# Message pass of a graph network: another order of the engines' steps, gathers and scatters in rows of four, and a row bound on scatters

**Trace summary.** One profiled execution on the slowest core, in us unless ns is written; L12 is line 12 of the kernel. 1 busy time (PEld: TensorE's weight loads), 2 busy tenths in 40 slices (PEclk: granted clock), 3 DMA queues, 4 the chain that ended last, 5 costly groups with the idle time before them and its releaser, 6 DMA issues. The chain is left out here.

```text
span 2753.6 us, 54162 instructions
## 1 busy us (share of the span) xinstructions
PE 2163.6 (79%) x16219; PEld 1883.9 (68%) x16219; DVE 2027.6 (74%) x6854; ACT 1540.1 (56%) x3284; POOL 1797.2 (65%) x1381
## 2 busy tenths in 40 slices
PE   3777999999588898888891656477777777758997
PEld 3667999999577798888881555444444454436775
DVE  5887888888333586676763888667777777757999
ACT  4997666666233354444442788544444444426887
POOL 7771777776577188888876777658888888860000
PEclk9999999999799999999995898889888988889999
DMA  7995555555299644444435999857777777758998
GB/s 222 318 316 167 113 113 113 114 113 118 26 341 358 212 89 83 85 87 83 90 55 167 410 417 417 335 173 207 210 196 202 203 202 201 200 116 345 406 406 340
DMA packets 297971, 576.18 MB, mean 209 GB/s; under 512 B 65872, under 2 KB 147344, under 8 KB 297872
## 3 DMA queue, kind: packets, MB, share of 16 engines
q1 hardware_dynamic: 188112, 485.01, 49.2%
q0 software_dynamic: 109760, 90.00, 20.7%
HBM read 368.35 MB, written 206.50 MB: 209 GB/s over the span
## 5 line engine op out<-in xcount | busy, mean ns | idle before, releaser
L1060 POOL DMA_INDIRECT s<-E_summed,c_scat x392 | 640.4, 1634 | 248.0 <-issue 101.8
L1288 PE MATMUL ps<-c_w,E_masked 128*128 128x128 f32 x6272 | 720.7, 276 | 2.3 <-DVE E_masked L1091 2.2
L1288 PEld LDWEIGHTS ps<-c_w,E_masked 128*128 128x128 f32 x6272 | 712.1, 193 | 3.1 <-DVE E_masked L1091 3.1
L1091 DVE SCALAR_TENSOR_TENSOR E_masked<-E_type_row,E_hT 128x512 f32<-128x512 int32 x784 | 484.1, 689 | 76.6 <-ACT E_hT L1208 64.8
L369 POOL DMA_INDIRECT gathered<-s,c_src x392 | 418.4, 1067 | 171.8 <-issue 117.9
L1422 POOL DMA_INDIRECT s<-E_summed,c_scat x196 | 322.2, 1644 | 92.1 <-issue 57.9
L1411 POOL DMA_INDIRECT E_ends<-h,c_near x196 | 224.3, 1145 | 74.9 <-issue 57.9
L1642 PE MATMUL ps<-E_same,E_normal 128*128 128x512 f32 (+3 forms) x392 | 167.8, 591 | 125.8 <-DVE E_normal L1504 125.8
L1642 PEld LDWEIGHTS ps<-E_same,E_normal 128*128 128x128 f32 x392 | 95.7, 255 | 224.9 <-DVE E_normal L1504 133.0
L369 POOL DMA_INDIRECT gathered<-in_x,c_src x196 | 189.7, 968 | 90.6 <-issue 58.8
L575 PE MATMUL ps<-c_sl,N_hT 128*128 128x128 f32 x1568 | 196.3, 279 | 24.8 <-DVE N_out L410 21.1
(11 more groups left out here) (134 smaller groups left out, 4388.6 us busy)
## 6 DMA issues: line engine op xcount, KB each, us to landing
s<-N_out SPq DMA_DIRECT2D x147, 512.0 KB, 8.2
N_xin<-in_x SPq DMA_DIRECT2D x98, 512.0 KB, 10.0
N_sin<-s SPq DMA_DIRECT2D x98, 512.0 KB, 6.7
E_dst_row<-in_dst_line SPq DMA_DIRECT2D x147, 256.0 KB, 4.5
E_type_row<-in_type SPq DMA_DIRECT2D x98, 256.0 KB, 3.5
N_xin<-s SPq DMA_DIRECT2D x49, 512.0 KB, 6.5
h<-N_h SPq DMA_DIRECT2D x49, 512.0 KB, 7.6
E_base<-s SPq DMA_DIRECT2D x49, 512.0 KB, 3.9
```

The source lines that it names most:

```text
L1060: pool.indirect_dma_start(s, bass.IndirectOffsetOnAxis(ap=c["scat"][:, k:k + 1], axis=0), summed[:, g % 2, t * D:(t + 1) * D], None, compu ...
L1091: nc.vector.scalar_tensor_tensor(out=masked[:, u % 2, r, :], in0=type_row[:, u, :], scalar=float(r), in1=hT[:, u % 2, :], op0=ALU.is_equal ...
L1288: ins = nc.tensor.matmul(ps[:, 2 + u % 2, t * D:(t + 1) * D], masked[:, u % 2, r, t * P:(t + 1) * P], w[:, r, :], start=(r == 0 and t == 0 ...
```

**Timings so far.**

- median of 3 runs: 2747.8 us (2746.51 to 2755.78)
- profiled execution: 2755.38 us, span 2753.6 us
- PE / PEld busy: 79% / 68%
- DVE / ACT / POOL busy: 74% / 56% / 65%
- message pass E3: about 1790 to 2480 us of the span
- second relational pass E2: about 1060 to 1480 us of the span

**Computes.**

```python
h = relu(layernorm(x))
# two relational layers (edge type picks one of 8 weights)
xt = einsum('nd,rde->rne', x, W); msg = xt[rel, src]
agg = segment_sum(msg, dst, 50000); x = relu(agg + x @ SW + b)
# x = x + result, h = relu(layernorm(x)), then the message layer:
edge_input = concatenate([x[src], x[dst], edge_attr])      # 128 + 128 + 64
h = relu(edge_input @ eW1 + eb1)
msg = layer_norm(relu(h @ eW2 + eb2), eg, ebeta)
node_agg = segment_sum(msg, dst, 50000)
upd = relu(concatenate([x, node_agg]) @ nW1 + nb1) @ nW2 + nb2
out = x_residual + layer_norm(x + upd, ng, nbeta)
```

**Change tried.** In E3 TensorE's order becomes hidden layer of i, turning of i+1, message layer of i, merge of i-1, out layer of i-1; ScalarE and VectorE are reordered to fit. GpSimd gathers four groups ahead of its loop and then issues four gathers and four scatters in a row. All scatters (E1, E2, E3) get a bound of the last node's row, above which an index is skipped without an error; the DRAM tables lose their spare rows, and the set-up its zeroing of them.

```diff
--- before.py
+++ after.py
@@ -41,7 +41,6 @@
 DUMP = NODES
 WINDOW = 4
 PAD_DST = DUMP + WINDOW * P
-ROWS_S = 50640
 NT = 8
 GN = NT * P
 GROUPS_N = 49
@@ -52,12 +51,10 @@
 UNROLL = 4
 assert GROUPS_E == GROUPS_N == 49
 LOOP_END = 11
-DUMP_FOLD = 5
 SETUP_AHEAD = 4
 N0_AHEAD = 40
 N1_AHEAD = 28
 N2_AHEAD = 49
-assert (ROWS_S - NODES) == P * DUMP_FOLD and PAD_DST < ROWS_S
 
 
 def sweep(eng, step):
@@ -221,7 +218,6 @@
         keep(name, [P, TILES_E], I32)
     for name in ("dstf", "dump_less_dst", "dump"):
         keep(name, [P, TILES_E])
-    keep("zeros", [P, D])
     return c
 
 
@@ -252,7 +248,6 @@
     src, dst, near, dstf, dump_less_dst, dump = (
         c[k] for k in ("src", "dst", "near", "dstf", "dump_less_dst", "dump"))
     bias_parts = [c["nb2_parts"], c["eb2_parts"]]
-    zeros = c["zeros"]
     loaded, pool_done, dve_done = sem("loaded"), sem("pool_done"), sem("dve_done")
 
     c["weights_loaded"], c["weights_all"] = sem("weights_loaded"), 16 * len(loads)
@@ -264,23 +259,17 @@
             for out, in_ in first_loads:
                 sp.dma_start(out, in_).then_inc(loaded, 16)
 
-            sp.wait_ge(dve_done, 1)
-            for s in ("s1", "s2", "s3"):
-
-                sp.dma_start(a[s][NODES:ROWS_S, :].rearrange("(p k) d -> p k d", k=DUMP_FOLD),
-                             each_tile(zeros, DUMP_FOLD)).then_inc(loaded, 16)
             for out, in_ in loads:
                 sp.dma_start(out, in_).then_inc(c["weights_loaded"], 16)
 
-            sp.wait_ge(loaded, 16 * (len(first_loads) + 3))
+            sp.wait_ge(loaded, 16 * len(first_loads))
 
         @block.vector
         def _(dve):
-            nc.vector.memset(zeros[:], 0.0).then_inc(dve_done, 1)
-            nc.vector.memset(eps[:], EPS)
+            nc.vector.memset(eps[:], EPS).then_inc(dve_done, 1)
             nc.vector.memset(one[:], 1.0)
 
-            dve.wait_ge(loaded, 16 * (len(first_loads) + 3))
+            dve.wait_ge(loaded, 16 * len(first_loads))
             nc.vector.tensor_copy(dstf[:], dst[:]).then_inc(dve_done, 1)
 
             dve.wait_ge(dve_done, 2)
@@ -1059,7 +1048,8 @@
                     k = g * GT + t
                     pool.indirect_dma_start(
                         s, bass.IndirectOffsetOnAxis(ap=c["scat"][:, k:k + 1], axis=0),
-                        summed[:, g % 2, t * D:(t + 1) * D], None, compute_op=ALU.add).then_inc(added, 16)
+                        summed[:, g % 2, t * D:(t + 1) * D], None,
+                        bounds_check=NODES - 1, oob_is_err=False, compute_op=ALU.add).then_inc(added, 16)
 
             for g in range(GROUPS_E):
                 gathers.issue(pool, x, gathers.issued + (1 if norm else 2))
@@ -1401,39 +1391,33 @@
 
         @block.gpsimd
         def _(pool):
-            def gather(g, q):
+            def gather(g):
                 u = g % UNROLL
-                if q == 0:
-
-                    wait(pool, turned, g - 3)
-                for t in (2 * q, 2 * q + 1):
+
+                wait(pool, turned, g - 3)
+                for t in range(GT):
                     k = g * GT + t
                     pool.indirect_dma_start(
                         ends[:, u, GE + t * D:GE + (t + 1) * D], None, a["h"],
                         bass.IndirectOffsetOnAxis(ap=c["near"][:, k:k + 1], axis=0)).then_inc(gathered[u], 16)
 
-            def scatter(g, q):
-                if q == 0:
-
-                    pool.wait_ge(summed_ready, g + 1)
-                    wait(pool, added, 64 * g)
-                for t in (2 * q, 2 * q + 1):
+            def scatter(g):
+
+                pool.wait_ge(summed_ready, g + 1)
+                wait(pool, added, 64 * g)
+                for t in range(GT):
                     k = g * GT + t
                     pool.indirect_dma_start(
                         a["s3"], bass.IndirectOffsetOnAxis(ap=c["scat"][:, k:k + 1], axis=0),
-                        summed[:, g % UNROLL, t * D:(t + 1) * D], None, compute_op=ALU.add).then_inc(added, 16)
-
-            for g in range(3):
-                gather(g, 0)
-                gather(g, 1)
+                        summed[:, g % UNROLL, t * D:(t + 1) * D], None,
+                        bounds_check=NODES - 1, oob_is_err=False, compute_op=ALU.add).then_inc(added, 16)
+
+            for g in range(UNROLL):
+                gather(g)
             for g in range(GROUPS_E):
-                for q in range(2):
-                    if g + 3 < GROUPS_E:
-                        gather(g + 3, q)
-                    if g > 0:
-                        scatter(g - 1, q)
-            for q in range(2):
-                scatter(GROUPS_E - 1, q)
+                if g + UNROLL < GROUPS_E:
+                    gather(g + UNROLL)
+                scatter(g)
 
             pool.wait_ge(added, 64 * GROUPS_E)
 
@@ -1514,12 +1498,12 @@
                     source_rows(*n, sources.group(UNROLL * n[0] + n[1]))
                     variances(*n)
                 equalities(i, u)
-                update(i, u)
-                message_variances(i, u)
                 if n:
                     scales(*n)
+                update(i, u)
+                add_nbeta(i, u)
+                message_variances(i, u)
                 message_norm(i, u)
-                add_nbeta(i, u)
 
             sweep(dve, step)
 
@@ -1578,16 +1562,16 @@
                     turned_rows(0, 0)
                 m, l, n = ahead(i, u, -1), ahead(i, u, 1), ahead(i, u, 2)
                 hidden_rows(i, u)
-                if m:
-                    sums_turned(*m)
-                messages(i, u)
+                if n:
+                    lx.deviations(nc, act, c["eps"], n[1], UNROLL * n[0] + n[1])
                 if l:
                     turned_rows(*l)
+                messages(i, u)
                 if n:
-                    lx.deviations(nc, act, c["eps"], n[1], UNROLL * n[0] + n[1])
                     normalise(*n)
                 lm.deviations(nc, act, c["eps"], u, UNROLL * i + u)
                 if m:
+                    sums_turned(*m)
                     sums(*m)
 
             sweep(act, step)
@@ -1659,12 +1643,11 @@
                     turn(0, 0)
                 m, n = ahead(i, u, -1), ahead(i, u, 1)
                 hidden_layer(i, u)
+                if n:
+                    turn(*n)
+                message_layer(i, u)
                 if m:
                     add_pairs(*m)
-                message_layer(i, u)
-                if n:
-                    turn(*n)
-                if m:
                     out_layer(*m)
 
             sweep(pe, step)
@@ -1677,7 +1660,7 @@
     sem = lambda name: ctx.enter_context(nc.semaphore(name))
     ps = ctx.enter_context(nc.psum_tensor("ps", [P, 8, 512], F32))
     for name in ("s1", "s2", "s3"):
-        a[name] = nc.dram_tensor(name, [ROWS_S, D], F32).ap()
+        a[name] = nc.dram_tensor(name, [NODES, D], F32).ap()
     a["h"] = nc.dram_tensor("h", [NODES, D], F32).ap()
     a["base"] = nc.dram_tensor("base", [NODES, D], F32).ap()
     a["xsrc"] = nc.dram_tensor("xsrc", [GROUPS_E * P, GE], F32).ap()
```

**Estimate beforehand.** It took GpSimd and the engines' loop to bound the message pass at 13.6 us per group, then GpSimd alone at 13.3; some 45 groups save about 15 us, start and set-up nothing, giving 2733 us, range 2700 to 2765.

**Outcome.** Change in run time: -0.61%.

The changed kernel takes 2735.28 us (median of 5 runs, 2733.93 to 2736.95) against 2749.79 us for the kernel before in the same comparison: ratio 0.9939, 95% interval 0.9913 to 0.9964. It is faster by 0.6%. The predicted time was 2733 us. Some executions of any kernel come out some per cent longer at random and are left out of the ratios, each of which is taken against the kernel before in its own comparison (medians of 2749.17 to 2754.9 us for the experiments).

What follows compares the result with a forecast made beforehand.

Steps and rivals of the forecast that it cites:

- The closed loop and the merge inside it: Message pass: engines' loop of 13.6 us per group contains the 3.1 us merge; without it 10.5 us, expected under 13 us.
- GpSimd sets the pace afterwards: Message pass: with the merge out of the engines' loop, GpSimd alone sets the pace, at about 13.3 us per group.
- 15 us from the steady pace over 45 groups: Message pass: going from 13.6 to 13.3 us per group over some 45 groups saves about 15 us.
- the start: Start of message pass: first merge some 3 us later, but two more gathers (2.6 us) done by then, so even.
- GpSimd's order "should save little": Message pass: GpSimd turning from gathers to scatters only once per group should save little.
- The row bound making each scatter dearer, the way to a slower kernel: Second relational and message pass: 0.1 us more on 392 scatters costs 39 us, about 2772 us; slower by over 0.3%: 0.20.
- The set-up adds nothing: Set-up: dropping three small stores beside a GpSimd that issues gathers all the time gains nothing.

**Why the prediction was right in size and wrong in where the gain lies.**

The measured cause: in the kernel before, the message pass was paced by a closed loop of TensorE, ScalarE and VectorE at 13.65 us per group. This is shown by a kernel that issued only half of the pass's scatters: GpSimd then idled 166 us in a stretch of 480 us, and the merged sums still came 13.66 us apart. The new order takes the pair merge out of that loop; the sums then come 11.4 us apart for the first groups. GpSimd's eight indirect DMAs can't follow and set the pace from about the tenth group on, at 13.56 us. So the change moves the limit from the engines to GpSimd, whose pace is only 0.1 us per group shorter. The pass gains 13 us (705.0 to 691.8 us), about 10 of them at its two ends and 3 in the 32 middle groups. Even those 3 are not shown to come from the orders: with both new orders but without the row bound, the middle groups were 13.66 us apart, as before, and the pass of 693.8 us had its whole gain at the ends.

Point by point:

- **The closed loop and the merge inside it: right.** I expected the loop without the merge to run below 13 us; 11.4 us is what the first groups show. In the steady stretch TensorE's turning waits 77.6 us of 480 for gathered rows, a wait that wasn't there before.
- **GpSimd sets the pace afterwards: right, but its pace was mis-sized.** I took 1.13 us for a gather and 1.6 us for a scatter, 13.3 us per group; it measured 13.56 us. The gathers came out better (1.03 us in the mean), the scatters worse (1.72 us). I carried the scatter's duration over from the relational pass, where VectorE has no 128x1024 operations. With the two of the message pass cut to 8 columns the mean scatter fell to 1.61 us, the pace to 13.07 us and the kernel to 2717.09 us. The Trainium skill, in "SBUF — State Buffer", section "A bandwidth-pool intuition that's wrong (but worth ruling out)", tells of a DMA issued by GpSimd beside a VectorE copy: GpSimd can't write the DMA's descriptors until VectorE releases a port that both share, and is blocked until the end of the VectorE operation plus some 115 ns. Here the operation is not a copy but one with two inputs, and the trace agrees in part: a scatter of 2.27 us ended 0.18 us after the addition it had met, and one that met none took 1.55 us. Others of the long ones end later than the rule says, up to 1.4 us after the VectorE operation.
- **15 us from the steady pace over 45 groups: wrong.** The middle of the pass gave 2.9 us. The total came out right by luck, through a term that I had set to zero, the start: the first merge was to come 3 us later and two more gathers to make up for it. It came 1.7 us earlier in the pass instead (29.9 and 31.6 us into it), the first scatter 2.2 us earlier, and from there to group 10 another 6.4 us were won. With GpSimd's order alone 4.3 us of these 6.4 appeared. In the old order only two gathers stand between a group's last scatter and the next group's first, which must wait for the landing: GpSimd lost 3.1 us in one such wait in the second group. With four gathers in a row that wait is gone.
- **GpSimd's order "should save little": right alone, wrong in combination.** Alone it changed nothing that can be measured in the whole time (2751.78 us, ratio 0.9988, 0.995 to 1.0027), since the engines' loop held at 13.68 us. But with only TensorE, ScalarE and VectorE reordered the kernel took 2796.53 us, ratio 1.0138 (1.006 to 1.0217), at 14.60 us per group, with 43.6 us of GpSimd waiting for landed scatters where the kernel before had almost none. I had priced the two orders as if each could be judged by itself, and missed this way to the slower side.
- **The row bound making each scatter dearer, the way to a slower kernel: didn't come.** With the bound alone the kernel took 2755.11 us, ratio 0.9975 (0.9939 to 1.0011), with scatters of 1622 and 1664 ns against 1634 and 1644. The 11.5 MB that are no longer written gave nothing that these runs can tell from zero.
- **The set-up adds nothing:** the first node pass starts at 26.2 and 26.3 us in the two traces.

Still open: whether the bound has a share of the gain once GpSimd is the limit, and why scatters land later (median 4.5 instead of 3.5 us) when only the engines are reordered. On the first: both orders without the bound took 2743.05 us, ratio 0.9983 (0.9954 to 1.0012), with a message pass of 693.8 instead of 691.8 us. That interval includes no gain at all and overlaps the changed kernel's (0.9913 to 0.9964), so by whole times neither the orders' gain without the bound nor the bound's share is shown.

**What to carry to other kernels.**

When two chains run at almost one pace, freeing one wins only the distance to the other in the steady stretch, and the other must be put in a form that stands the new phase: here the engines' order alone cost 1.4%, GpSimd's alone gave nothing measurable, both together with the row bound won 0.6%. To find which chain sets the pace, take work from one and see whether the other moves; an engine without a visible wait need not be the limit. A duration carried over from another stage holds only where the other engines do there what they do here.

**What was not expected of the hardware.**

- GpSimd's indirect DMAs stretch when they meet VectorE operations with two inputs: from 1.54 us up to over 2.2 us for a scatter, from 0.94 up to about 2 us for a gather. In the changed kernel the 40 scatters that met no VectorE operation took 1.54 to 1.58 us, the 87 that met a 128x1024 one 1.87 us in the mean. A part of GpSimd's busy share is thus time in which it is held up. That may also be why GpSimd showed almost no wait in the kernel before, though half the scatters could be left out there without moving the pace; no run isolates it.
- An index above the row bound costs the scatter instruction neither more nor less on GpSimd (1622 against 1634 ns in the relational passes), with 12.8% fewer bytes in its queue (78.51 against 90.00 MB).
